# Decay exponents of a bidirectional Mamba-2 layer on eight cores: four heads in one product of all 128 rows, with every engine's steps in another order

### What is the reference?

```python
def segsum(a):
    c = jnp.cumsum(a, axis=-1)
    d = c[..., :, None] - c[..., None, :]
    return jnp.where(tril, d, -jnp.inf)
...
Acum = jnp.cumsum(Ab, axis=-1)
L = jnp.exp(segsum(Ab))                       # 128 x 128 for each chunk and head
Yd = jnp.einsum('bcln,bcsn,bhcls,bcshp->bclhp', C, B, L, Xd)
states = jnp.einsum('bcln,bhcl,bclhp->bchpn', B, decay_states, Xd)
...
Yo = jnp.einsum('bcln,bchpn,bhcl->bclhp', C, states, jnp.exp(Acum))
```

### What was edited?

The product with the selecting column for each head is replaced by one product for four heads. A second operand `er` is built: `fill_er` on GpSimd writes minus one into the rows of the sums (from the constant `nsel`), and twelve transfers inside the core's memory (three for each chunk) copy the sums of all 8 heads of one part from `cT` into one row of `er` each. `cT` now holds each chunk's rows in a block of its own with zeros elsewhere, and has three rows of ones beside each chunk's sums. `take_parts` is four copies in place of one, `cT` is cleared by GpSimd, the constant `sel` and its two bf16 copies on VectorE are gone, and the orders of all engines are new. Two small buffers (`back`, `scl`) move, and the zeros of the warming products are spread from a quarter of the width.

```diff
 "tensor" (around the turned sums and the first exponents)
-        turn_lb turn_parts turn_lx light_state turn_lx light_state light_state turn_lx turn_lx light_state
-        turn_lx project_z light_state turn_lx light_state front_e turn_ob front_x light_state light_state
+        turn_lx turn_lx turn_parts turn_lb turn_lx light_state light_state turn_lx turn_lx light_state
+        turn_lx light_state turn_lx turn_lx project_z light_state light_state front_x light_state
+        light_state front_e make_g front_x turn_ob diag_t front_e from_state to_state diag_m to_state
...
 "vector" (around the taking of the sums)
-        sum_later tap1 sum_later sum_later tap2 tap1 tap1 take_sums tap2 tap2 tap0 light_weight weigh weigh
-        weigh weigh weigh weigh weigh tap1 weigh tap2 weigh take_parts take_state weigh weigh weigh tap1 tap1
+        sum_later sum_later sum_later tap1 tap1 tap2 tap1 take_sums tap2 tap1 tap2 tap2 tap0 light_weight
+        weigh weigh weigh weigh tap1 tap2 weigh weigh take_parts weigh weigh weigh weigh take_state tap1
...
 "gpsimd" (around the splitting of the sums)
-        weight_scale tap0_add weight_scale tap0_add tap0_add tap0_add tap0_add parts parts parts tap0_add
-        tap0_add parts tap0_add parts tap0_add tap0_add tap0_add pool_center pool_center decayed_inputs
+        tap0_add weight_scale tap0_add weight_scale tap0_add tap0_add tap0_add parts tap0_add parts fill_er
+        tap0_add parts tap0_add parts tap0_add parts tap0_add tap0_add tap0_add pool_center pool_center
...
+            sy.wait_ge(parts_taken, Q)
+            sy.wait_ge(er_filled, 1)
+            for t in range(Q):
+                for p in range(3):
+                    row = er[t * ROWS + 3 * HEADS + p:t * ROWS + 3 * HEADS + p + 1].rearrange("r h d l -> r (h d l)")
+                    sums = cT[t * ROWS + p * HEADS:t * ROWS + (p + 1) * HEADS, :, t, :]
+                    sy.dma_start(row, sums).then_inc(er_loaded[t], 16)
...
             def front_e(n):
-                pe.wait_ge(parts_taken, 1)
+                for one in er_loaded:
+                    pe.wait_ge(one, 3 * 16)
                 for half in range(2):
                     take(e_bank(half), e_taken, 2 * n + half + 1)
+                    pe.matmul(e_bank(half)[:].rearrange("p (h l) -> p h l", l=P), cT[:, direction(n), chunk(n), :],
+                              er[:, half * HEADS // 2:(half + 1) * HEADS // 2, direction(n), :],
+                              start=True, stop=False, skip_group_check=True)
                     pe.matmul(e_bank(half)[:].rearrange("p (h l) -> p h l", l=P), identb[:],
                               negmask[:, direction(n), :].unsqueeze(1).to_broadcast([P, HEADS // 2, P]),
-                              start=True, stop=False, skip_group_check=True)
-                    for h in range(HEADS // 2):
-                        i = chunk(n) * HEADS + half * HEADS // 2 + h
-                        pe.matmul(e_bank(half)[:, h * P:(h + 1) * P], selb[:, 0, i:i + 1].to_broadcast([P, P]),
-                                  cT[:, direction(n), :], start=False, stop=False, skip_group_check=True)
-                    lo = chunk(n) * HEADS + half * HEADS // 2
-                    pe.matmul(e_bank(half)[:].rearrange("p (h l) -> p h l", l=P), cT[:, direction(n), :],
-                              selb[:, 1, lo:lo + HEADS // 2].unsqueeze(2).to_broadcast([P, HEADS // 2, P]),
                               start=False, stop=True, skip_group_check=True).then_inc(e_ready, 1)
...
             def constants(i):
-                v.tensor_copy(selb[:, 0, :], c("sel")).then_inc(consts_made, 1)
-                v.tensor_scalar(selb[:, 1, :], c("sel"), -1.0, None, ALU.mult).then_inc(consts_made, 1)
...
             def take_parts(i):
                 dve.wait_ge(parts_turned, 1)
-                v.tensor_copy(cT[:], dt_bank[:, 0:P].bitcast(BF16).rearrange("p (d l) -> p d l", d=2)).then_inc(parts_taken, 1)
+                dve.wait_ge(parts_cleared, 1)
+                for t in range(Q):
+                    rows = slice(t * ROWS, (t + 1) * ROWS)
+                    v.tensor_copy(cT[rows, :, t, :],
+                                  dt_bank[rows, 0:P].bitcast(BF16).rearrange("p (d l) -> p d l", d=2)).then_inc(parts_taken, 1)
...
             def fills(i):
-                g_.memset(pc[:], 0.0).then_inc(fills_made, 1)
+                g_.memset(pc[:, :, 0:3 * HEADS], 0.0).then_inc(fills_made, 1)
+                g_.memset(pc[:, :, 3 * HEADS:3 * HEADS + 3], 1.0).then_inc(fills_made, 1)
+                g_.memset(pc[:, :, 3 * HEADS + 3:], 0.0).then_inc(fills_made, 1)
+                g_.memset(cT[:], 0.0).then_inc(parts_cleared, 1)
...
+            def fill_er(i):
+                pool.wait_ge(cb_loaded, 16)
+                g_.tensor_copy(er[:], c("nsel").unsqueeze(2).unsqueeze(3).to_broadcast([P, HEADS, 2, P])).then_inc(er_filled, 1)
```

More of the change, by code:

```diff
@@ L111 @@
     "tensor": """
[L112 to L116, removed]
@@ L117 @@
-        project_z project_z turn_lx turn_lx light_state light_state light_state light_state turn_lx turn_lx
-        turn_lb turn_parts turn_lx light_state turn_lx light_state light_state turn_lx turn_lx light_state
-        turn_lx project_z light_state turn_lx light_state front_e turn_ob front_x light_state light_state
-        front_x make_g front_e from_state to_state front_x diag_t diag_m front_e from_state diag_t diag_m
-        to_state front_e diag_t diag_m from_state front_e front_x front_e to_state diag_t diag_m from_state
@@ L122 @@
[L122 to L125, removed]
-    "vector": """
[L127 to L133, removed]
-        sum_later tap1 sum_later sum_later tap2 tap1 tap1 take_sums tap2 tap2 tap0 light_weight weigh weigh
-        weigh weigh weigh weigh weigh tap1 weigh tap2 weigh take_parts take_state weigh weigh weigh tap1 tap1
[L136 to L146, removed]
@@ L147 @@
-    "scalar": """
[L148 to L158, removed]
@@ L159 @@
-    "gpsimd": """
-        fills group_rstd group_rstd weight_low group_rstd normalise weight_low tap0_add group_rstd tap0_add
-        weight_low normalise tap0_add tap0_add group_rstd weight_scale normalise weight_scale tap0_add
-        weight_scale tap0_add weight_scale tap0_add tap0_add tap0_add tap0_add parts parts parts tap0_add
-        tap0_add parts tap0_add parts tap0_add tap0_add tap0_add pool_center pool_center decayed_inputs
[L164 to L169, removed]
+        keep_warm turn_xn keep_warm turn_xn project_half project_half project_x project_half project_x
@@ new lines @@
+        project_x project_half project_x turn_xn project_x turn_xn project_dt project_x project_x turn_xn
+        turn_xn project_x project_dt project_x keep_warm project_x turn_xn turn_lb turn_xn project_x turn_xn
+        project_dt project_dt project_x turn_dt project_halo project_x turn_weights project_x project_x
+        project_x turn_lx project_x project_x turn_lx project_x turn_lb project_x cumulate project_x
+        project_z project_z project_z turn_lx turn_lx light_state light_state light_state light_state
@@ new lines @@
+        turn_lx turn_lx turn_parts turn_lb turn_lx light_state light_state turn_lx turn_lx light_state
+        turn_lx light_state turn_lx turn_lx project_z light_state light_state front_x light_state
+        light_state front_e make_g front_x turn_ob diag_t front_e from_state to_state diag_m to_state
+        from_state diag_t front_x front_e diag_m front_e from_state diag_t front_e diag_m front_x front_e
+        diag_t to_state diag_m from_state turn_ob front_x make_g front_x front_x from_state to_state diag_t
@@ new lines @@
+        diag_m front_e to_state front_e diag_t from_state diag_m to_state from_state diag_t diag_m turn_u
+        own_rows front_x from_state out_proj diag_t diag_m turn_u turn_u own_rows out_proj own_rows out_proj
+        turn_u own_rows out_proj turn_qd ffn turn_qd ffn turn_qd turn_qd ffn ffn keep_warm keep_warm
+        keep_warm""",
+    "vector": """
+        statistics dve_normalise statistics dve_normalise dve_normalise dve_normalise weight_low take_lo
+        weight_low take_lo statistics tap1 group_shift tap1 tap2 tap2 statistics take_lo take_lo tap1
+        weight_round tap1 tap2 group_shift weight_round tap1 tap2 tap0 weight_round tap2 take_lo statistics
+        weight_round tap1 tap2 group_shift weight_round tap1 tap2 take_lo tap1 weight_round take_lo tap2
+        take_lo tap0 tap1 tap1 tap2 take_lo tap1 tap2 take_dt constants abs_dt tap1 tap2 tap2 soften tap0
+        soften tap1 soften own_front soften tap2 soften soften tap1 soften own_front soften tap2 soften tap1
+        soften own_front soften tap1 soften tap2 soften tap2 soften sum_later tap0 sum_later sum_later
+        sum_later sum_later sum_later tap1 tap1 tap2 tap1 take_sums tap2 tap1 tap2 tap2 tap0 light_weight
+        weigh weigh weigh weigh tap1 tap2 weigh weigh take_parts weigh weigh weigh weigh take_state tap1
```

(68 more changed lines are left out.)

### What does the profiler show before the change?

The page is one execution under the profiler, slowest core; times in us unless marked ns, Lnnn a source line. Parts: engine busy times, 40 slices in busy tenths (PEclk is TensorE's granted clock), DMA queues, the critical chain, the costliest instruction groups (busy, mean ns, idle before and its releaser), DMA issues.

```text
span 156.4 us, 2741 instructions; the slowest of 8 cores (155.2 to 156.4 us)
## 1 busy us (share of the span) xinstructions
PE 140.9 (90%) x811; PEld 102.8 (66%) x811; DVE 129.5 (83%) x277; ACT 106.2 (68%) x171; POOL 93.7 (60%) x116
## 2 busy tenths in 40 slices
PE   6849768998998996999999999999999999999574
PEld 2239646756785663865566677776876886987342
DVE  1389999999999999945786999999467588999972
ACT  3045979999999999599988972389995541142030
POOL 2123599989943003275633359799999893677340
PEclk9999999999999999999999999999999999999999
DMA  4999920000000000000000000000000000000012
GB/s 128 205 306 343 322 109 0 4 0 2 0 0 0 2 4 2 0 0 0 4 0 0 0 4 0 2 0 2 4 0 0 0 4 0 0 0 2 2 65 73
DMA packets 2607, 6.23 MB, mean 40 GB/s; under 512 B 288, under 2 KB 1056, under 8 KB 2592
## 3 DMA queue, kind: packets, MB, share of 16 engines
q1 hardware_dynamic: 2592, 6.04, 12.8%
HBM read 5.52 MB, written 0.52 MB: 39 GB/s over the span
## 4 chain that ended last, share of the span: by engine, by line
PE 48%; issue 13%; DVE 13%; POOL 10%; ACT 10%; DMA 4%; SPq 1%; DVEq 0%; POOLq 0%; ACTq 0%
PE bank L619 9%; PE bank L757 7%; PE bank L833 7%; DMA space_x<-x_light 4%; PE bank L809 3%; PE bank L817 3%; PE bank L748 3%; DVE bank L1062 3%; POOL space_a L1541 2%; ACT bank L1345 2%; ACT space_a L1315 2%; PE bank L796 2%; PE bank L782 2%; PE bank L799 2%; PE bank L791 2%
## 5 line engine op out<-in xcount | busy, mean ns | idle before, releaser
L1521 POOL TENSOR_TENSOR space_o<-space_o,tap 128x512 f32<-128x512 f32 x11 | 14.1, 1285 | 21.0 <-ACT tap L1359 18.5
L619 PE MATMUL bank<-xnh,wih 128*128 128x512 f32 (+1 forms) x50 | 19.4, 388 | 3.9 <-DVE space_o L1062 1.6
L619 PE MATMUL bank<-xnl,wih 128*128 128x512 f32 (+1 forms) x50 | 17.9, 358 | 0.0
L619 PE MATMUL bank<-xnh,wil 128*128 128x512 f32 (+1 forms) x50 | 17.9, 358 | 0.0
L1345 ACT ACTIVATE bank<-bank,cb 128x512 f32<-128x512 f32 x21 | 15.6, 758 | 0.2
L833 PEld LDWEIGHTS bank<-space_x,space_a 128*128 128x128 f32 x128 | 15.0, 192 | 0.6 <-issue 0.5
L833 PE MATMUL bank<-space_x,space_a 128*128 128x64 f32 x128 | 15.2, 272 | 0.0
L619 PEld LDWEIGHTS bank<-xnh,wih 128*128 128x128 f32 x50 | 9.4, 188 | 8.1 <-issue 5.7
L1091 DVE TENSOR_TENSOR space_x<-bank,wl 128x512 f32<-128x512 f32 x12 | 8.1, 688 | 6.6 <-PE bank L757 4.8
L1400 ACT ACTIVATE space_a<-bank 128x512 f32<-128x512 f32 x16 | 9.0, 594 | 6.2 <-PE bank L799 6.2
L1062 DVE SCALAR_TENSOR_TENSOR bank<-space_a,cb,bank 128x512 f32<-128x512 f32 x18 | 13.1, 739 | 0.0
(11 more groups left out here) (215 smaller groups left out, 406.7 us busy)
## 6 DMA issues: line engine op xcount, KB each, us to landing
space_x<-x_light SPq DMA_DIRECT2D x2, 512.0 KB, 8.3
cb<-cblock SPq DMA_DIRECT2D x1, 640.0 KB, 9.7
space_o<-w_in_t SPq DMA_DIRECT2D x1, 520.0 KB, 9.3
space_x<-x_light SPq DMA_DIRECT2D x2, 256.0 KB, 4.4
space_o<-w_in_t SPq DMA_DIRECT2D x1, 512.0 KB, 7.1
xo<-x_own SPq DMA_DIRECT2D x1, 512.0 KB, 10.5
wo<-w_out_t SPq DMA_DIRECT2D x1, 512.0 KB, 8.7
out<-space_a SPq DMA_DIRECT2D x4, 128.0 KB, 1.7
```

The source lines that it names most:

```text
L619: done = pe.matmul(place, left[a](kk), right[b](kk), start=(at == 0), stop=(at == len(pairs) - 1))
L1521: g_.tensor_tensor(conv_of(k), conv_of(k), tap[:, i % 2, :], ALU.add).then_inc(pool_conv_done, 1)
```

### How fast was the old version?

| | before |
|---|---|
| median of 3 runs | 174.97 us (174.75 to 175.34) |
| profiled execution, first to last instruction of the slowest core | 156.4 us |
| spans of the 8 cores | 155.2 to 156.4 us |
| TensorE busy | 140.9 us (90%), 811 matmuls |
| VectorE busy | 129.5 us (83%) |
| ScalarE busy | 106.2 us (68%) |
| GpSimd busy | 93.7 us (60%) |
| granted TensorE clock, median of each die | 1.000, 1.000 |
| output transfer of 128 KB, from issue to landing | 1.7 us |

### What was predicted before the run?

The prediction took TensorE to bound the kernel in the stage of the own heads. From 174.97 us it took 2.2 us of saved products and added 0.4 us of leftover waits: 173.2 us, range 170.8 to 176.0 us.

### What happened to the run time?

Change in run time: -8.8%.

| | before | after |
|---|---|---|
| median, measured together | 174.86 us (174.51 to 175.34, 4 runs) | 159.87 us (159.24 to 160.69, 4 runs) |
| ratio | | 0.912 (0.907 to 0.918) |
| span of the profiled execution, slowest core | 156.4 us | 157.4 us (this execution: 159.24 us) |
| TensorE busy | 140.9 us, 811 matmuls | 143.5 us, 747 matmuls |
| VectorE, GpSimd busy | 129.5, 93.7 us | 128.8, 98.0 us |

The time fell by 15.0 us (174.86 - 159.87), and the span of the profiled execution rose by 1.0 us. After, time and span are 1.84 us apart; before, the median and the profiled span are 18.5 us apart. So the profile before may show an execution that is not like those that were timed. That is the first thing to settle, before any row of it is compared.

A forecast was written before the change was run, and what follows sets the result against it.

The forecast's parts named there:

- The step that failed: Stage of the own heads: the profile's rows show TensorE busy for all of both stretches, so it bounds the 174.97 us.
- Half the exponents' third piece goes: Decay exponents on TensorE's chain: each half keeps two of three 0.22 us pieces; 16 halves make 3.5 us.
- Only 2.2 us of it come through: Stage of the own heads: VectorE full from 84 to 104 us, GpSimd nearly full after; about 2.2 us of 3.5 saved.
- The transfers take 6.6 us: Between turned sums and first exponents: twelve issues of 0.41 us make 4.9 us, plus 1.7 us for a landing.
- hidden by the new order: Ahead of the first exponents: 3 to 4 us more room mostly hides TensorE's wait of about 2 us for transfers.
- The rest of the order nets to zero: Remaining shuffles of the order: zero on balance, uncertain by a microsecond or more; 0.4 us goes to leftover waits.

### Why was the prediction wrong?

The prediction was 173.2 us, in a range of 170.8 to 176.0; the measured time is 159.87 us.

**The step that failed** is the first one: that the rows of the profiled execution show what bounds the time of 174.97 us. They showed a span of 156.4 us and a granted clock of 1.0. The 18.5 us between span and time were put down to the start and the end of the program, ahead of the prediction, and were left standing in its sum, which has no term for the clock. Repeated with spans beside times, every execution has only 1.7 to 2.4 us outside the span of its slowest core. The rest was TensorE's clock. The forecast said faster and the kernel became faster, but that is luck: none of the terms of the sum brought it.

**The main cause of the 15 us.** In 32 of 41 further executions of the kernel before, on four chips, at least one pair of cores had a mean granted clock of 0.82 to 0.89. In the one of them whose trace was kept, these cores are granted 0.81 of the full clock from about 15 us on to the end. The 32 took 172.7 to 175.7 us; the 9 without such a core took 157.9 to 159.5 us. The changed kernel had none in 4 executions, at 159.2 to 160.7 us. The clocks of the executions of before that were timed beside the changed kernel are not recorded, but at 174.51 to 175.34 us they lie where, of that kernel, only executions with such cores lie. With the new order alone, without the new product, no core was at 0.83 in 5 executions (164.65 us) while the kernel before had one in 16 of 16 in that session; with the new product alone in the old order one was in 6 of 6 (177.69 us). So it is the order that keeps the clock up, and the product alone does not. The order also costs time: the spans of its cores are 4.5 us longer than those of full-clock cores of the kernel before in the same session (160.4 against 155.8 us, means). The product added to the new order gives about that back (164.65 to 159.87 us, by medians of different sessions), while in the old order it costs 9.8 us on full-clock cores.

**What in the order.** TensorE's own first steps are not needed for it: with them put back into the new order the clock stayed up in 4 of 4 executions, and with them alone in the kernel before it fell in 2 of 4. With only the first steps of VectorE's and ScalarE's lists changed, it fell in 1 of 6 executions against 10 of 11 for the kernel before beside it, and the time was 161.74 against 173.65 us. In the old order two steps that wait for the constants to land stand ahead of the splitting of the weights, and this splitting then runs beside TensorE's first long stretch of products. On the mean of the cores, in an execution that fell, VectorE and ScalarE were busy 1.37 and 1.12 us of the 1.5 us from 12.0 us on; in the changed kernel, where that work lies ahead of the stretch, 0.32 and 0.28 us.

That less work at once is what keeps the clock up is argued, not shown, and some rows speak against it as a rule for a single core. In the execution that fell, core 2 kept the full clock with 1.34 and 1.50 us in that window, beside 1.37 and 1.50 us on core 5, which fell. With the new product in the old order, a core fell with only 0.46 and 0.54 us (core 5, whose pair, core 4, had 1.40 and 1.27 us). The execution of before that was profiled first had 1.31 and 1.23 us (mean) and did not fall, one execution with the early steps changed fell, and on one chip no execution fell. The edit to the early steps also loosened TensorE's own stretch, to 1.35 us busy of 1.50 (mean) against 1.50, and the two effects were not separated. Which of the two engines it is was not tried.

The Trainium skill ("TensorE: Matmul & The Clock Gate", in "Seeing it yourself") tells of a peak-current limit that takes TensorE to 13/16 of its clock once a third core of a die runs dense products. The figure agrees: the stretches here are granted 0.81. The page says that the whole die falls; here single pairs fell, such as cores 0 and 1 at 0.829 beside cores 2 and 3 at 0.989 and 1.000 in one execution, and in 9 of 41 executions no core did, so the measurement decides.

**The terms of the sum that can be judged apart from it:**

- Half the exponents' third piece goes, 0.22 us for each of 16 halves: right. Each half has two pieces of 0.22 us after. On the mean of the cores, the stage from the first exponents to the last step's products is 49.4 us with the new order alone and 46.4 us with the product too, 3.0 us less against the 3.5 us that were counted.
- Only 2.2 us of it come through because VectorE and GpSimd are full: too low for the stage, where 3.0 us came through. The new order took another 1.8 us off it (51.2 to 49.4 us).
- The transfers take 6.6 us, at 0.41 us an issue and 1.7 us for the landing: wrong in size. The issues take about 0.72 us each here (8.8 us for twelve), and from the first issue to the last landing it is 9.9 us. That they are hidden by the new order was right: from the taking of the sums to the first exponents there are 12.0 us after against 4.5 before (means), 7.5 us more where 3 to 4 were counted, and on no core does TensorE wait for a transfer. In the old order TensorE waited 5.7 us, where the prediction had about 2.
- The rest of the order nets to zero, give or take a microsecond: too small. It is the order that decides the clock, and on cores with the full clock the order alone costs 4.5 us. With the product the part ahead of the exponents is 2.9 us longer than before (82.9 to 85.8 us). In the profiles, cores that kept the full clock are 1.3 us shorter than before (154.4 against 155.7 us), but near the end of the kernel more cores have a stretch at half the clock, three of eight against one, and those end at 157.1 to 157.4 us and set the time.

The windows of core 5 of the changed kernel show that last point:

```profile
140.00:147.00 7.00, 4.28 (x18) 2.72 (x18) 6.93 (x29) 0.99 (x3) 2.62 (x5) 0.92 0.06 20
147.00:157.00 10.00, 9.16 (x25) 5.31 (x25) 3.15 (x9) 1.32 (x4) 2.18 (x3) 0.55 0.11 39
```

TensorE is busy 4.28 of 7 us in the first, with a granted clock of 0.92; in the second the clock is 0.55 on the mean, and 0.50 from 147 to 156 us. Where no core falls to 0.81, the kernel before takes 158.94 us (median of 7 executions on one chip) and the changed kernel 159.87 us: by medians of different sessions, the change gains nothing there, and is perhaps 0.9 us slower.

### What carries over to other kernels?

Compare the span of the profiled execution with its own time before reading a row, or with the median where its own time isn't recorded, as before the change here: if they lie further apart than in other kernels, here 18.5 against 1.8 us, the profile may be of an execution unlike the timed ones, and a prediction from its rows misses what sets the time. On all eight cores, list span and granted clock of each core for many executions and on more than one chip; a change can gain or lose 15 us only by how often it lets the clock fall, as the order of steps did here. A product that costs 9.8 us in one order gave back 4.8 us in another, so judge a change of products and one of order both alone and together. A transfer on the way to a first use is priced by its own issue time (0.72 us here), which a large load's issue (0.41 us) doesn't give.

### What was not expected of the hardware?

- The granted clock has a third level, 0.81, beside full and half. In the kept trace of the kernel before it begins about 15 to 16 us into the kernel and then holds to the end, and costs 16 us of span (155 to 171 us). It comes for both cores of a pair at once and not for the die: 29 of 64 pairs in one session of the kernel before.
- The same kernel fell in 16 of 16, 6 of 7, 10 of 11 and 0 of 7 executions in four sessions, each on another chip. Since no chip was used twice, chip and session can't be told apart.
- TensorE's list of steps does not settle it: with the same list on TensorE, changed first steps of VectorE and ScalarE took it from 10 of 11 to 1 of 6 executions. How closely TensorE's products follow each other changed with them.
- GpSimd's spread of 128x2048 elements into bf16 took 1.88 us, so it was no cost that mattered.
